# Attention stage re-scheduled into score-and-maximum slots, with masks, normalisation and operand stacking done in other ways

**Trace summary.** How to read it: one execution, slowest core, us unless ns; L and a number is a source line. 1 busy time by engine, 2 the same in 40 slices (tenths; PEclk the granted TensorE clock), 3 DMA queues, 4 the chain that set the end, 5 groups by cost and what they waited for, 6 DMA issues and landing times.

```text
span 3934.7 us, 79784 instructions
## 1 busy us (share of the span) xinstructions
PE 3516.9 (89%) x22400; PEld 1832.1 (47%) x22400; DVE 2534.5 (64%) x5887; ACT 2004.9 (51%) x4384; POOL 1639.9 (42%) x2008
## 2 busy tenths in 40 slices
PE   8999989999489999898988999898989899898997
PEld 5666646666234444444443444444444444444443
DVE  5555533222277777677777777677777777677775
ACT  3333322222146565665656555665556555665565
POOL 1111115554444444444444444444444444444431
PEclk9999989999679999999999999999999999999999
DMA  4444435565322332323232232323232232323231
GB/s 163 144 144 144 144 134 159 140 160 141 72 60 63 74 76 62 81 51 89 50 88 69 67 77 61 82 49 89 51 87 65 70 78 60 80 50 89 53 79 50
DMA packets 299667, 348.53 MB, mean 89 GB/s; under 512 B 82560, under 2 KB 223488, under 8 KB 298768
## 3 DMA queue, kind: packets, MB, share of 16 engines
q1 hardware_dynamic: 225008, 236.69, 21.6%
q0 software_dynamic: 61216, 81.91, 9.6%
q10 hardware_dynamic: 13056, 25.17, 1.7%
HBM read 132.16 MB, written 92.31 MB: 57 GB/s over the span
## 4 chain that ended last, share of the span: by engine, by line
PE 51%; DVE 9%; issue 7%; ACT 5%; SPq 1%; ACTq 0%; DMA 0%; POOL 0%; DVEq 0%; POOLq 0%
PE ps_o L1441 14%; PE ps_m L1409 11%; PE ps_s L1428 11%; PE ps_x L1383 6%; DVE mx L1274 5%; ACT probs L1219 3%; PE ps_x L1455 3%; PE ps_m L1412 2%; PE ps_s L1431 2%; PE ps_x L1397 2%; DVE s_d L1315 1%; DVE mx L1279 1%; ACT gate L1193 1%; ACT L1193 0%; ACT qk L1149 0%
## 5 line engine op out<-in xcount | busy, mean ns | idle before, releaser
L1274 DVE TENSOR_REDUCE mx<-ps_m 128x1 f32<-128x512 f32 (+3 forms) x3072 | 1552.3, 552 | 682.2 <-PE ps_m L1412 465.5
L1219 ACT ACTIVATE probs<-ps_s 128x512 f32<-128x512 f32 (+3 forms) x3072 | 1302.3, 494 | 625.1 <-PE ps_s L1431 454.4
L1428 PE MATMUL ps_s<-qs,ks 99*128 99x512 bf16 (+3 forms) x3072 | 889.1, 336 | 161.6 <-ACT probs L1219 114.9
L1409 PE MATMUL ps_m<-ks,qs 96*128 96x512 bf16 (+3 forms) x3072 | 933.2, 335 | 22.8 <-DVE mx L1274 11.6
L1441 PE MATMUL ps_o<-probs,v 128*32 128x512 f32 (+3 forms) x6144 | 663.9, 504 | 0.1
L1428 PEld LDWEIGHTS ps_s<-qs,ks 99*128 99x128 bf16 x3072 | 287.3, 98 | 650.7 <-ACT probs L1219 379.9
L1409 PEld LDWEIGHTS ps_m<-ks,qs 96*128 96x128 bf16 x3072 | 297.2, 99 | 530.6 <-DVE mx L1274 364.3
L1412 PE MATMUL ps_m<-mask_qk,ident_bf 128*128 128x128 bf16 x2048 | 449.1, 224 | 0.0
L1431 PE MATMUL ps_s<-mask_kq,ident_bf 128*128 128x128 bf16 x2048 | 425.0, 222 | 0.0
L1088 POOL TENSOR_TENSOR rs<-qc,part 128x512 f32<-128x512 f32 x128 | 152.6, 1193 | 484.6 <-ACT part L1166 484.6
L1113 POOL DMA_DIRECT2D oT<-o_norm x512 | 261.6, 605 | 210.8 <-DVE o_norm L1307 192.7
(11 more groups left out here) (121 smaller groups left out, 4310.2 us busy)
## 6 DMA issues: line engine op xcount, KB each, us to landing
qs<-part SPq DMA_DIRECT2D x1280, 32.0 KB, 2.0
ks<-part SPq DMA_DIRECT2D x1280, 32.0 KB, 2.0
x_t<-in_L_attn_x_dram SPq DMA_DIRECT2D x32, 512.0 KB, 5.0
table_dram<-xn SPq DMA_DIRECT2D x32, 512.0 KB, 5.5
xnT_dram<-xnT ACTq DMA_DIRECT2D x32, 512.0 KB, 5.7
e_w_gu<-fn_expert_gate_up_w_dram SPq DMA_DIRECT2D x64, 256.0 KB, 4.6
xT<-xnT_dram SPq DMA_DIRECT2D x32, 512.0 KB, 3.9
oT<-o_norm POOLq DMA_DIRECT2D x512, 32.0 KB, 2.0
```

The source lines that it names most:

```text
L1219: act.activation(probs[:, u % 2, h, 0:w], ps_s[:, (u * GH + h) % NBUF, 0:w], ACT.Exp, scale=HD ** -0.5).then_inc(p_done, 1)
L1274: dve.tensor_reduce(mx[:, kh, h, qt:qt + 1], ps_m[:, c % NBUF, 0:w], AX_X, ALU.max).then_inc(mx_done, 1)
L1409: last = pe.matmul(ps_m[:, c % NBUF, 0:w], qs[g][0:NT, h, qt * P:(qt + 1) * P], ks[g][0:NT, h, kh * HALF:kh * HALF + w], start=True, stop= ...
L1428: last = pe.matmul(ps_s[:, (u * GH + h) % NBUF, 0:w], ks[g][0:NT + NPART, h, kt * P:(kt + 1) * P], qs[g][0:NT + NPART, h, q0:q0 + w], star ...
```

**Old kernel.**

- median of three runs: 3936.74 us (3936.05 to 3945.03)
- the profiled execution: 3936.53 us, span 3934.7 us
- TensorE busy: 3516.9 us, 89%
- VectorE busy: 2534.5 us, 64%
- ScalarE busy: 2004.9 us, 51%
- GpSimd busy: 1639.9 us, 42%
- DMA: 299667 packets, 348.53 MB
- mean granted TensorE clock: 0.96

**Task.**

```python
xn = layernorm(x)
# attention: 16 heads of 16, rotary embedding on q and k, causal, scale 1/4
q, k, v = split(xn @ w_qkv); q, k = rope(q), rope(k)
p = softmax(where(causal, q @ k.T * scale, -1e9))
s = (p @ v) @ w_proj + b_proj
# mixture of 64 experts (top 8, capacity 128) and a shared expert
g = silu(moe(xn))
return x + s * g
```

**Patch.**

- Each turn is 48 slots; in slot i TensorE does score product i, then at most one piece of other work, then one maximum product. Maxima run 20 slots further ahead than before, with `mx` doubled. Values lag two units, with three buffers of probabilities.
- The mask products go. The maximum side adds the mask within VectorE's pass over a diagonal chunk (`tensor_tensor_reduce`, which also writes a bf16 tile); the score side sets the masked probabilities to zero with a GpSimd select between exponential and values.
- The output sums are turned by TensorE (fp32 transposes), scaled by VectorE straight from PSUM, and turned back by TensorE; no VectorE transposes and no GpSimd DMAs.
- The bf16 parts are written to a tensor in DRAM (3 DMAs a turn) and read back stacked (12 DMAs for all heads), in place of 48 DMAs between SBUF tensors, 8 of them by GpSimd.
- The bias is a product with two float32r rows; gate, product and sum are done in place in `y_d`, the final sum by GpSimd.

```diff
-NBUF = 3
-POOL_TERMS = (5,)
+EARLY = 20
+LAG = 2
+NPROBS = 3
+def keep(g, part):
+    sp.dma_start(parts_dram[g, part], parts[g % 2][part]...).then_inc(parts_out[g % 2], 16)
+def stack(g, part):
+    for t in range(len(TERMS_Q)):
+        for dst, which, row in ((qs[g], TERMS_Q[t], 0), (ks[g], TERMS_K[t], GD)):
+            if which == part:
+                sp.dma_start(dst[r, :, :], parts_dram[g, part, row:row + GD].rearrange("(h d) n -> d h n", d=HD))...
...
+def hide_later(q, u):                                   # GpSimd
+    pool.wait_ge(p_done, q * NS + (u + 1) * GH)
+    pool.affine_select(diag, diag, pattern=[[0, GH], [1, P]], compare_op=ALU.is_ge, fill=zero_reg,
+                       base=0, channel_multiplier=-1).then_inc(masked, 1)
...
 def reduce(q, i, turn):                                 # VectorE
-    dve.tensor_reduce(mx[:, kh, h, qt:qt + 1], ps_m[:, c % NBUF, 0:w], AX_X, ALU.max)
+    if kh == qt // 4:
+        dve.sem_inc(waited, 1)
+        dve.tensor_tensor_reduce(unmasked[:, n % NBUF, 0:w], ps_m[:, n % NBUF, 0:w], later[:, HALF - w:HALF],
+                                 1.0, LOWEST, ALU.add, ALU.max, into)
+    else:
+        dve.tensor_reduce(into, ps_m[:, n % NBUF, 0:w], AX_X, ALU.max)
 def normalise(q, g, half):
-    dve.transpose(o_turned[:, half], o_sum[:, half])
-    dve.reciprocal(...); dve.tensor_tensor(...)
-    dve.transpose(o_norm[:, half], o_turned[:, half])
+    dve.reciprocal(o_inv, heads[:, :, :, HD:HD + 1])    # heads is ps_x
+    dve.tensor_tensor(o_q[:, half, ...], heads[:, :, :, 0:HD], o_inv...to_broadcast(...), ALU.mult)
...
 def max_scores(...):                                    # TensorE; scores likewise
-    last = pe.matmul(ps_m..., start=True, stop=not diag)
-    if diag:
-        last = pe.matmul(ps_m[:, c % NBUF, w - P:w], ident[:, :], mask_qk[:, :], start=False, stop=True)
+    pe.matmul(ps_m..., start=True, stop=True).then_inc(mx_ps, 1)
+def turn_heads(half):                                   # turn_back: the same from o_q
+    for t in range(HALF // P):
+        last = pe.transpose(ps_x[:, t * P:(t + 1) * P], o_sum[:, half, t * P:(t + 1) * P], ident[:, :])
 def body(b, first, last):
+    for i in range(NS):
+        scores(g, q, i, ...)
+        ...                                             # pieces at fixed slots, each with its wait
+        if i % GH == 1:
+            values(g, q, u - LAG)                       # or the last units of the turn before
+        if seeks(last, g, i):
+            max_scores(mg, q, i)
```

More of the change, by code:

```diff
@@ L867, in attention @@
         w_o = sb("w_o", [P, DC, D])
-        bias = sb("bias", [P, 1, D])
+        bias = sb("bias", [2, D])
+        bias_parts = sb("bias_parts", [2, D], F32R)
+        bias_lo = sb("bias_lo", [2, D], F32R)
+        ones_row = sb("ones_row", [2, P], F32R)
         xT = sb("xT", [P, 2, DC, BLK])
@@ L940, in diagonal, with chunk, known @@
             return kt // 4 == half
[L942 to L968, removed]
+        masked_before = [sum(diagonal(w) for w in range(u)) for u in range(NU + 1)]
+        def chunk(c):
+            pair, rest = c // (NCH // 2), c % (NCH // 2)
+            qt, kh = CHUNKS[rest // 2]
+            return pair, rest % 2, qt, kh, min(HALF, (qt + 1) * P - kh * HALF)
+        def known(q):
+            return isinstance(q, int)
         def per_batch(engine, body):
@@ L980, in target, with projects, projects_values, seeks @@
             return b + t // NG, t % NG, b * NG + t
+        def projects(last, g):
+            return not (last and g >= NG - AHEAD)
+        def projects_values(last, g):
+            return g == 0 or (g == 2 and not last)
+        def seeks(last, g, i):
+            return not last or g + 1 + (EARLY + i) // NCH < NG
         with nc.Block() as block:
@@ new lines, in stack_rest, with send @@
+                def stack_rest(g, q):
+                    sp.wait_ge(low_done, q * 2 + 2)
+                    keep(g, 2)
+                    sp.wait_ge(parts_out[g % 2], uses(g, q) + 48)
+                    stack(g, 1)
+                    stack(g, 2)
+                def send(b):
+                    for j in range(4):
+                        sp.wait_ge(out_done, b * 4 + (j + 1))
+                        sp.dma_start(out[bass.ds(b * S + j * 2 * P, 2 * P)].rearrange("(t p) d -> p t d", p=P),
+                                     y_d[:, j]).then_inc(out_sent, 16)
@@ new lines, in add_odd @@
+                def add_odd(b):
+                    for j in range(2):
+                        pool.wait_ge(xd_in[j + 2], (b + 1) * 32)
+                        pool.sem_inc(waited, 1)
+                        pool.dma_start(y_d[:, j + 2], y_odd[bass.ds(b * BLK + j * 2 * P, 2 * P)]
+                                       .rearrange("(t p) d -> p t d", p=P), accum_op=ALU.add).then_inc(odd_in, 16)
+                def hide_later(q, u):
+                    pool.wait_ge(p_done, q * NS + (u + 1) * GH)
+                    pool.sem_inc(waited, 1)
+                    diag = probs[:, u % NPROBS, :, 0:P]
+                    pool.affine_select(diag, diag, pattern=[[0, GH], [1, P]], compare_op=ALU.is_ge, fill=zero_reg, base=0,
+                                       channel_multiplier=-1).then_inc(masked, 1)
@@ L1083, in rope_split, with add_x @@
+                def add_x(b, j):
+                    pool.wait_ge(gated, b * 4 + (j + 1))
+                    pool.sem_inc(waited, 1)
+                    pool.tensor_tensor(y_d[:, j], y_d[:, j], x_d[:, j], ALU.add).then_inc(out_done, 1)
+                for q in range(AHEAD):
+                    for n in range(2):
+                        turn_cos(q, n)
+                        turn_sin(q, n)
+                        turn_add(q, n)
                     for n in range(2):
-                        pool.wait_ge(high_done, a + (n + 1))
@@ L1135, in body @@
-                        if g == 0 and not first:
-                            pool.wait_ge(pr_ps, b * 4)
-                        move_heads(g, q, 0)
+                        project = projects(last, g)
+                        tb, tg, tq = target(b, g, AHEAD)
+                        hide_later(q, 0)
+                        if project:
+                            turn_cos(tq, 0)
+                        hide_later(q, 1)
+                        if project:
+                            turn_sin(tq, 0)
+                            turn_add(tq, 0)
@@ new lines, in body @@
+                        hide_later(q, 2)
+                        if project:
+                            turn_cos(tq, 1)
+                        hide_later(q, 3)
+                        if project:
+                            turn_sin(tq, 1)
+                            turn_add(tq, 1)
+                            rest(tg, tq, 0)
+                        hide_later(q, 5)
+                        if project:
+                            rest(tg, tq, 1)
+                        if g == 1 and not first:
+                            add_x(b - 1, 0)
@@ new lines, in body @@
+                        hide_later(q, 6)
+                        if project:
+                            low(tg, tq, 0)
+                        if g == 1 and not first:
+                            add_x(b - 1, 1)
+                        hide_later(q, 7)
+                        if project:
+                            low(tg, tq, 1)
+                        if g == 1 and not first:
+                            add_x(b - 1, 2)
+                        hide_later(q, 8)
+                        if g == 1 and not first:
+                            add_x(b - 1, 3)
@@ L1139, in _ @@
+                        if g == NG - 1:
+                            add_odd(b)
                 per_batch(pool, body)
-                move_heads(NG - 1, B * NG - 1, 1)
+                for j in range(4):
+                    add_x(B - 1, j)
             @block.scalar
@@ L1200, in _ @@
                         v_out(0, 0, 1)
-                    high(q, q, 0, 1 if q >= 2 else None)
-                    high(q, q, 1, None)
-                    mid(q, q, 0)
-                    mid(q, q, 1)
+                    for n in range(2):
+                        high(q, q, n)
+                    for n in range(2):
+                        mid(q, q, n)
                 max_rows(0, 0)
@@ L1276, in split_max, with reduce @@
-                def split_max(q):
+                def reduce(q, i, turn):
+                    c = (EARLY + i) % NCH
+                    pair, side, qt, kh, w = chunk(c)
+                    par = (turn + 1 + (EARLY + i) // NCH) % 2
+                    n = NCH + EARLY + i
+                    if c == 0 and (not known(q) or q >= 1):
+                        dve.wait_ge(m_split, q + 1)
+                    dve.wait_ge(mx_ps, q * NCH + (n + 1))
+                    into = mx[:, par, kh, pair * 2 + side, qt:qt + 1]
+                    if kh == qt // 4:
+                        dve.sem_inc(waited, 1)
```

(150 more changed lines are left out.)

602 lines of the change are left out of this document (272 added, 330 removed).

**After the run.** Run time went down by 5.1%.

The changed kernel takes 3737.86 us (median of four, 3732.89 to 3747.83) where the kernel before took 3940.57 (median of four): a ratio of 0.9489, interval 0.9462 to 0.9516, 203 us less. The forecast was 3803 us.

What follows compares the result with a forecast made beforehand. TensorE was taken to bound the kernel, busy 38.6 us of a 42.4 us turn. With its work unchanged, 64 turns x 2.1 us of recovered idle time gave 134 us: 3937 - 134 = 3803 us, range 3690 to 3940.

Steps and rivals of the forecast that it cites:

- TensorE's work hardly changes; balance zero: TensorE, per turn: mask products removed save 3.0 us; twelve fp32 turns add 2.7 us and bias products about 0.3.
- Of 3.8 us in which TensorE is idle in a turn, 2.1 come back: TensorE's idle time: even slots, maxima 20 slots ahead and three probability buffers recover 2.1 of 3.8 us a turn.
- the two places that the forecast named: Waits for VectorE (6.8% of chain) and ScalarE (3.3%): score slots without maximum slots at a turn's end, and the maximum's turn.
- A turn takes 42.4 us: Steady part of the kernel before: four heads of one batch take 42.4 us, from 96 reductions in 169.5 us.
- VectorE allows it: VectorE loses 2.8 us of transposes and 1.4 us of operations a turn, leaving about 27, if fused add-and-maximum costs 686 ns.
- The selects are hidden behind a lag of two units: GpSimd gains eight selects at 1.27 us, 10 us, loses its DMA issues; the lag of two units hides them.

**Why the forecast held, and which of its steps did not.**

The kernel was forecast at 3803 us, 134 less than before, and took 3738, 203 less. The time lay in the range and the way was as forecast, but its two main steps missed, and to opposite sides: that the number came out no further off is in part luck. A turn below is four heads of one batch, 48 slots, of which the kernel makes 64.

**Main cause.** The order of one score product and one maximum product in each of 48 slots is what turned the other parts into time. With the maxima gathered in 36 of the 48 slots, and nothing else taken back (they only came up to 12 slots sooner), the kernel took 3928 us, 190 of the 203 us gained. With four maxima to three slots VectorE became the limit there: these 36 slots took 35.7 us in place of 31.2, of which some 2.0 are the twelve products moved into them (an estimate), and VectorE's reductions held 10.4% of the chain of waits in place of 4.9%. The 12 slots left, where TensorE waited for ScalarE, won back only 1.5 us. The order needs three other parts for its full worth, as each of them taken back alone shows: the mask products put back cost 151 us; two VectorE transposes ahead of each normalisation, 172; the stacking by 48 transfers, 114. A lag of one unit with two probability buffers cost 68. These sums overlap and do not add up. In the kernel before, removing the mask products gave 84 us alone, and the even order alone made it 165 us slower.

**"TensorE's work hardly changes; balance zero": wrong.** It is the sum of three terms. The mask products were put at 3.0 us a turn from their share of the chain; their stream is 58 ns each, 3.7 us for 64, as the timeline of the kernel before shows (a maximum product, its mask, the next score product; start, duration):

```profile
2469.70 0.39 PE L1409 MATMUL ps_m<-ks,qs 96*128 96x512 bf16 x1
2469.93 0.22 PE L1412 MATMUL ps_m<-mask_qk,ident_bf 128*128 128x128 bf16 x1
2469.99 0.38 PE L1428 MATMUL ps_s<-qs,ks 99*128 99x512 bf16 x1
```

The twelve fp32 turns (transposes on TensorE) were put at 0.22 us each, the price of an fp32 product of that size in the value projection. The changed kernel's timeline has four of them between 2409.50 and 2409.94 us:

```profile
2409.50 0.60 PE L1485 MATMUL ps_x<-a_ident,o_sum 128*128 128x128 f32 x4
2409.94 0.22 PE L1479 MATMUL ps_m<-ks,qs 96*128 96x128 bf16 x1
```

That is 0.11 each, 1.3 us a turn instead of 2.7, and making them twice cost 75 us in all, 1.2 us a turn. A transpose is half as dear as a product of the same shape and type here. The Trainium skill, "TensorE: Matmul & The Clock Gate", section "Terms", says that the transpose mode is four times faster for fp32; the rows of this case show two times (108 ns against 224). The bias products, for which the forecast had 0.3 us a turn with no row behind it, took 0.31 us each, two a turn, so 0.6. The balance is -3.7 + 1.3 + 0.6 = -1.8 us a turn, or 115 us, where the forecast had none.

**"Of 3.8 us in which TensorE is idle in a turn, 2.1 come back": too large.** TensorE's idle time went from 4.0 to 3.4 us a turn. Of the 3.15 us won in a turn, 3.15 - 1.8 = 1.35 us are not in the balance above. 0.6 of them are this idle time; that the rest are waits between products close enough to count as busy is argued, not shown. Over half of the freed TensorE time would have become waits in the old order, as the old kernel without mask products showed (idle 4.0 to 5.4 us a turn). So the two errors, 1.8 us too little and 0.75 us too much, partly cancelled: 3.15 against 2.1 us. Of the two places that the forecast named, the wait at the turn of the maxima went as it said (from 44 us in a stretch of 2000 to none). The waits for exponentials fell from 80 to 48 us there, but waits for VectorE's reductions rose from 8 to 52.

**"A turn takes 42.4 us": wrong, it was 43.9.** The figure came from reductions counted in a stretch of 169.5 us, shorter than the four turns (175.6 us) that it was taken for.

**"VectorE allows it": right for the change as made, but VectorE had less room than its share suggests.** The fused add-and-maximum takes 686 ns for 512 columns, the plain reduction 688, plus 83 ns for reading the accumulator, a separate instruction. That an operation which writes out its accumulator is two instructions stands in the Trainium skill, "VectorE: DVE Perf Modes", section "Two Vector instructions with no wait between them"; the trace agrees, with 2048 such reads. VectorE's relief from transposes was named as room; it was a condition: 2.8 us a turn put back on an engine that is idle 29% cost 2.7 us a turn, 1.4 of it in idle time of TensorE and at most 1.0, an estimate, by a lower granted clock (0.94 in place of 0.96).

**"The selects are hidden behind a lag of two units": right.** GpSimd's eight selects a turn take 635 ns each, half of the estimate, and TensorE's weight loads waited for them 7.7 us in 1100.

**Missing from the forecast: the stacking.** The change moves it from 48 transfers a turn to 15, and the forecast gave that no term. In the kernel before, it was no wait of note: TensorE waited for the transfers that place the maxima 8.6 us in the whole run. In the changed kernel 48 transfers fill SyncE's queue at 0.59 us an issue, 28 us of a 41 us turn, and delay the placing of the maxima: 114 us when put back, with 83.8 us of such waits in a stretch of 2000.

**What stays open.** Why the even order made the kernel before 165 us slower is settled only in part. Its trace has TensorE waiting 129 us in a stretch of 2000 for VectorE's reductions (7.5 before), largely while VectorE was at the transposes of the normalisation, and 16 us for stacked operands. But neither transposes nor stacking was taken out of it, and its other pieces stood in coarser lumps. With maxima 10 slots ahead in place of 20 it took 4124 us, no better; there TensorE waited 89 us in 2000 for the parts of the maxima in their place, so this run does not price the stacking.

**What to carry to other kernels.**

When TensorE alternates in program order between two consumers through three PSUM buffers each, an engine at 71% busy can still be on the path: 2.8 us a turn added to VectorE cost 2.7. So price what a change puts on such an engine or takes off it where it stands between two passes, and not by its share. Removing TensorE work pays by the schedule around it: the same 64 products a turn were worth 84 us in the kernel before and 151 us in the changed one. Before adding a schedule's gains up, take parts back one at a time; here four parts cost 114 to 190 us each out of 203, so none of them has a price of its own. And read the share of a chain from many turns: in two turns VectorE's reductions seemed nearly gone (1.6%), in 49 turns they held 4.9%.

**What the runs showed of the hardware that was not expected.**

- An fp32 128x128 transpose on TensorE starts the next matmul after 108 ns, an fp32 product of that shape after 224 ns (two entries of 112 ns).
- GpSimd's select over 128x512 fp32 took 635 ns, its fp32 product or sum of two tensors of that size 1270 ns.
- With more waits TensorE's mean granted clock was lower: 0.97 of full speed in the stretch 1400 to 3400 us with the mask products put back (118 us of TensorE idle), 0.96 in the changed kernel (165), 0.95 with the maxima in 36 slots (218), 0.94 with VectorE's transposes added (220). The trace has 147 us at 1.2 GHz in the changed kernel's stretch and 225 in the last one. So a wait can cost somewhat more than its own length, though idle time alone does not set the clock: the kernel before has 181 us idle at 0.97.
